# Reordering VectorE's work in the block loop of a window-attention and token-routing layer, and copying the score mask into PSUM with VectorE

### What is the reference?

```python
x = x + attn(ln(x, eps=1e-6))            # windows of 16 tokens, 4 heads, softmax over 16 keys
t = x.reshape(16, 16384, 128)
logits = ln(t, eps=1e-5) @ gate_w.T + gate_b          # 64 experts
probs = softmax(logits, axis=1)                       # over the tokens
vals, idx = top_k(probs, 8)                           # 8 tokens of each expert and image
pooled = sum_k(x[idx] * vals)
rows = gelu(pooled @ weight1) @ weight2               # one row for each expert
t[idx] += rows * vals
```

### Which lines change?

In VectorE's slot the addition that makes `t` (`ps_y + b`) now stands right behind the first statistics, ahead of `mdiff`, `csum` and `nmr`. The tiny variance operations move forward by one place each: `mdiff2` ahead of the transposition, `cvar` ahead of the maximum, and `vareps` ahead of the subtraction. The copy of the mask into `ps_s` leaves ScalarE's slot and stands in VectorE's, right behind the subtraction that reads `ps_s`. VectorE waits once, ahead of the loop, for `mask_sb`.

```diff
--- before.py
+++ after.py
@@ -520,9 +520,6 @@
                             act.wait_ge(v_done, n - XT - 2 + 1)
                         nc.scalar.activation(windows(xnT[(u - XT) % 2]), grouped(ps_x[:, :]), ACT.Copy)\
                             .then_inc(xnT_ready, 1)
-                    if has(SC - 1):
-                        after(act, shifted, n - (SC - 1))
-                        nc.scalar.activation(ps_s[:, :], mask_sb[:, :], ACT.Copy).then_inc(masked, 1)
                     if has(QKV):
                         i = (u - QKV) % 2
                         act.wait_ge(k_done, n - QKV + 1)
@@ -580,6 +577,7 @@
                 dve.wait_ge(base_ready, 1)
                 dve.sem_inc(chunk_kept, 1)
                 dve.wait_ge(consts_set, 4)
+                dve.wait_ge(gwT_ready, 3)
 
                 def step(n, u, has, chunk):
                     i = u % 2
@@ -593,6 +591,12 @@
                         for j in range(J):
                             ins = dve.bn_stats(r[:, j, :], xin[u % 4][:, C * j:C * j + C])
                         ins.then_inc(raw_x_ready, 1)
+                    if has(LN2):
+
+                        dve.wait_ge(xb_ready, n - LN2 + 1)
+                        dve.wait_ge(y_done, n - LN2 + 1)
+                        b = xt[(u - LN2) % 8]
+                        dve.tensor_tensor(b, ps_y[:, :], b, ALU.add).then_inc(t_ready, 1)
                     if ln1 or ln2:
 
                         after(dve, cvar_ready, n)
@@ -618,12 +622,11 @@
                         dve.scalar_tensor_tensor(out=nmr[m][:, lo1:hi1], in0=mean2[m][:, lo1:hi1], scalar=-0.5,
                                                  in1=rstd[m][:, lo1:hi1], op0=ALU.mult, op1=ALU.mult)\
                            .then_inc(nmr_ready, 1)
-                    if has(LN2):
-
-                        dve.wait_ge(xb_ready, n - LN2 + 1)
-                        dve.wait_ge(y_done, n - LN2 + 1)
-                        b = xt[(u - LN2) % 8]
-                        dve.tensor_tensor(b, ps_y[:, :], b, ALU.add).then_inc(t_ready, 1)
+                    if ln1 or ln2:
+                        dve.wait_ge(mdiff_ready, n + 1)
+                        dve.scalar_tensor_tensor(out=mdiff2[:, lo:hi], in0=mdiff[:, lo:hi], scalar=C / 4.0,
+                                                 in1=mdiff[:, lo:hi], op0=ALU.mult, op1=ALU.mult)\
+                           .then_inc(mdiff2_ready, 1)
                     if has(PT):
 
                         k = (u - PT) % 2
@@ -633,10 +636,11 @@
                             dve.wait_ge(pv_done, n - PT - 2 + 1)
                         dve.transpose(pT[k], pr[k]).then_inc(pT_ready, 1)
                     if ln1 or ln2:
-                        dve.wait_ge(mdiff_ready, n + 1)
-                        dve.scalar_tensor_tensor(out=mdiff2[:, lo:hi], in0=mdiff[:, lo:hi], scalar=C / 4.0,
-                                                 in1=mdiff[:, lo:hi], op0=ALU.mult, op1=ALU.mult)\
-                           .then_inc(mdiff2_ready, 1)
+                        dve.wait_ge(csum_ready, n + 1)
+                        dve.wait_ge(mdiff2_ready, n + 1)
+                        after(dve, var_ready, n)
+                        dve.tensor_tensor(cvar[:, lo:hi], mdiff2[:, lo:hi], csum[:, lo:hi], ALU.add)\
+                           .then_inc(cvar_ready, 1)
                     if has(SC):
 
                         k = (u - SC) % 2
@@ -644,11 +648,11 @@
                         dve.wait_ge(scored, n - SC + 1)
                         dve.tensor_reduce(mx[k][:, :], s16, X, ALU.max).then_inc(mx_ready, 1)
                     if ln1 or ln2:
-                        dve.wait_ge(csum_ready, n + 1)
-                        dve.wait_ge(mdiff2_ready, n + 1)
-                        after(dve, var_ready, n)
-                        dve.tensor_tensor(cvar[:, lo:hi], mdiff2[:, lo:hi], csum[:, lo:hi], ALU.add)\
-                           .then_inc(cvar_ready, 1)
+                        dve.wait_ge(cvar_ready, n + 1)
+                        after(dve, rstd_ready, n - 1)
+                        dve.scalar_tensor_tensor(out=vareps[i][:, lo:hi], in0=cvar[:, lo:hi], scalar=1.0 / C,
+                                                 in1=eps8[:, lo:hi], op0=ALU.mult, op1=ALU.add)\
+                           .then_inc(var_ready, 1)
                     if has(SC):
                         dve.wait_ge(mx_ready, n - SC + 1)
                         if has(SC + 2):
@@ -656,12 +660,10 @@
                         dve.tensor_tensor(pr[k].rearrange("p (a m) -> p a m", m=32), s16,
                                           mx[k][:, :].unsqueeze(2).to_broadcast([P, G, 32]), ALU.subtract)\
                            .then_inc(shifted, 1)
-                    if ln1 or ln2:
-                        dve.wait_ge(cvar_ready, n + 1)
-                        after(dve, rstd_ready, n - 1)
-                        dve.scalar_tensor_tensor(out=vareps[i][:, lo:hi], in0=cvar[:, lo:hi], scalar=1.0 / C,
-                                                 in1=eps8[:, lo:hi], op0=ALU.mult, op1=ALU.add)\
-                           .then_inc(var_ready, 1)
+                    if has(SC - 1):
+                        if has(SC):
+                            dve.wait_ge(shifted, n - SC + 1)
+                        dve.tensor_copy(ps_s[:, :], mask_sb[:, :]).then_inc(masked, 1)
                     if u == 4 and chunk is not None:
 
                         dve.wait_ge(l_ready, CH * chunk + CH)
```

### What does the profiler show before the change?

The page is one execution under the profiler, slowest core; times in us unless marked ns, Lnnn a source line. Parts: engine busy times, 40 slices in busy tenths (PEclk is TensorE's granted clock), DMA queues, the critical chain, the costliest instruction groups (busy, mean ns, idle before and its releaser), DMA issues. The chain is left out here.

```text
span 4010.5 us, 155775 instructions
## 1 busy us (share of the span) xinstructions
PE 3700.1 (92%) x52174; PEld 2823.1 (70%) x52174; DVE 3830.4 (96%) x11826; ACT 3351.2 (84%) x7059; POOL 3114.9 (78%) x3747
## 2 busy tenths in 40 slices
PE   8999999999999999999999999999999999994161
PEld 6777777777777777777777777777777777773051
DVE  8999999999999999999999999999999999997795
ACT  7999999999999999999999999999999999993020
POOL 7888788878887788878887888778887888785617
PEclk9999999999999999999999999999999999997585
DMA  4555555555555555555555555555555555563261
GB/s 133 152 149 146 146 154 147 148 147 147 152 149 146 146 150 152 147 146 148 148 150 146 148 151 148 147 146 154 147 148 146 147 151 151 146 178 111 61 235 38
DMA packets 372004, 581.93 MB, mean 145 GB/s; under 512 B 88688, under 2 KB 91312, under 8 KB 371952
## 3 DMA queue, kind: packets, MB, share of 16 engines
q1 hardware_dynamic: 366576, 572.43, 50.3%
q0 software_dynamic: 4096, 8.32, 0.7%
q10 hardware_dynamic: 1280, 0.53, 0.1%
HBM read 173.05 MB, written 138.94 MB: 78 GB/s over the span
## 5 line engine op out<-in xcount | busy, mean ns | idle before, releaser
L325 POOL TENSOR_SCALAR tn<-arena_a,rstd,nmr 128x128 f32<-128x128 f32 x2048 | 899.2, 454 | 251.9 <-DVE nmr L618 251.9
L502 ACT ACTIVATE arena_b<-arena_d,nmr,rstd 128x128 f32<-128x128 f32 x2048 | 848.9, 505 | 101.7 <-DVE nmr L618 101.4
L349 POOL TENSOR_TENSOR rstd<-vareps,minus_half 128x8 f32<-128x8 f32 (+1 forms) x521 | 846.8, 1625 | 82.7 <-DVE vareps L662 37.8
L356 POOL TENSOR_TENSOR arena_c<-arena_c,rc 128x512 f32<-128x512 f32 x512 | 537.3, 1049 | 322.2 <-DVE rc L709 315.7
L337 POOL TENSOR_TENSOR arena_a<-arena_d,bp_sb 128x512 f32<-128x512 f32 x512 | 651.9, 1273 | 60.5 <-POOL tn L325 10.1
L419 PE MATMUL bank<-arena_b,w_sb 128*128 128x512 f32 x1024 | 577.1, 645 | 1.1 <-ACT arena_b L521 1.1
L453 PE MATMUL bank<-wp_sb,oT 128*128 128x128 f32 x4096 | 547.5, 277 | 15.0 <-ACT oT L511 14.5
L412 PE MATMUL bank<-arena_b,arena_c 128*32 128x128 f32 x16384 | 544.8, 273 | 12.7 <-DMA arena_b<-arena_c 12.0
L398 PE MATMUL bank<-arena_a,arena_b 128*32 128x128 f32 x16384 | 544.1, 273 | 2.6 <-ACT bank L525 2.6
L446 PE MATMUL bank<-w_sb,arena_b 128*128 128x128 f32 x4096 | 541.6, 275 | 0.0
L398 PEld LDWEIGHTS bank<-arena_a,arena_b 128*32 128x32 f32 x16384 | 459.0, 110 | 111.3 <-issue 42.6
(11 more groups left out here) (130 smaller groups left out, 7202.6 us busy)
## 6 DMA issues: line engine op xcount, KB each, us to landing
arena_d<-in_x SPq DMA_DIRECT2D x512, 256.0 KB, 3.0
arena_a<-arena_b SPq DMA_DIRECT2D x2048, 64.0 KB, 2.3
arena_b<-arena_c SPq DMA_DIRECT2D x2048, 64.0 KB, 2.0
out<-arena_a SPq DMA_DIRECT2D x512, 256.0 KB, 3.0
w1r<-in_L_ffn_weight SPq DMA_DIRECT2D x64, 256.0 KB, 5.9
w2r<-in_L_ffn_weight SPq DMA_DIRECT2D x64, 256.0 KB, 5.1
arena_a<-out,toku POOLq DMA_INDIRECT x64, 2.5
out<-arena_a,put_u POOLq DMA_INDIRECT x64, 2.3
```

The source lines that it names most:

```text
L325: ins = pool.tensor_scalar(tn[k][:, C * j:C * j + C], t[:, C * j:C * j + C], rstd[i][:, 4 + j:5 + j], nmr[i][:, 4 + j:5 + j], ALU.mult, AL ...
L349: pool.tensor_tensor(rstd[i][:, lo:hi], vareps[i][:, lo:hi], minus_half[:, lo:hi], ALU.pow)\
L356: pool.tensor_tensor(b, b, rc[k][:, :].unsqueeze(2).to_broadcast([P, G, 32]), ALU.mult)\
L502: ins = nc.scalar.activation(xn[i][:, C * j:C * j + C], xin[(u - XN) % 4][:, C * j:C * j + C], ACT.Identity, bias=nmr[i][:, j:j + 1], scal ...
```

### What were the times without the change?

| what | value |
|---|---|
| time, median of 3 runs | 4009.82 us (4008.83 to 4011.53) |
| the profiled execution's own time | 4012.23 us |
| its span in the profile | 4010.5 us |
| busy: TensorE (matmul) | 3700.1 us (92%) |
| busy: VectorE | 3830.4 us (96%) |
| busy: ScalarE | 3351.2 us (84%) |
| busy: GpSimd | 3114.9 us (78%) |
| granted TensorE clock, mean | 0.969 of full speed |
| slots from 1000 to 3000 us | 283, so 7.07 us each, 56.5 us for a chunk of eight |
| VectorE's slots of one chunk (start of the first statistics to the next, from 2015.12 us on) | 6.88, 6.56, 6.39, 6.35, 6.35, 8.53 us, and one of 9.11 us just before them |

### Did it help?

The kernel now needs 5.6% more time.

The changed kernel takes 4234.34 us (median of 4 runs, 4230.07 to 4235.9) against 4010.2 us (4008.83 to 4011.53): a ratio of 1.0557, 95% interval 1.0539 to 1.0576. It is 5.6% slower, where 1.4% faster was forecast. The profiled execution has a span of 4233.0 us.

The account below looks back on a forecast made before the run. GpSimd's loop was to bound plain slots at 6.35 us, with TensorE next at 55.1 us a chunk. Of 1.3 us gained a chunk, 0.9 us times 64 chunks gave 58 us, so 3952 us, range 3920 to 4000.

Parts of the forecast that it names:

- its 0.65 us: VectorE's vareps in a plain slot: 0.81 us, held off by GpSimd's L337, against about 0.16 us free; moving it saves 0.65.
- The mask copy costs 0.60 us: The mask copy added to VectorE's slot: 0.60 us, taken from the spacing of the subtraction of the same size.
- 0.1 us of waiting for the subtraction: VectorE's mask copy waits about 0.1 us for the subtraction; the addition hides another 0.1 us after the statistics.
- the strongest way to slower: Addition beside L356 held off, nmr 0.6 us behind L356: 59 us a chunk, 4170 us; slower in any way 0.10.
- GpSimd's loop of 6.35 us: L325 to the end of L356, 5.92 us, then mdiff and nmr, 0.43 us; earlier vareps saves perhaps 0.05 us.
- plain slots: Slots of the block loop held at GpSimd's 6.35 us, said to gain 0.05 us each.
- the long slots: Two slots where GpSimd has slack, gaining about 0.3 and 0.35 us; the two after them 0.3 and 0.15 us.
- VectorE's own work in a plain slot: VectorE's operations in a plain slot: 6.35 - 0.65 - 0.24 + 0.60 + 0.1 - 0.1, given as 6.05 us.
- A chunk gains 0.9 us: Of the 1.3 us a chunk gains on VectorE, 0.9 us was taken, times 64 chunks: 58 us.
- TensorE's 55.1 us: TensorE stands next after VectorE: its slot of 6.89 us makes 55.1 us a chunk, plus some stall.
- the sum over VectorE's chunk: Gains of plain and long slots added over a chunk: about 1.3 us, from 56.5 to 55.2 us.

### Why was the prediction wrong?

**What made it slower.** The changed kernel took 4234.34 us against 4010.2 us because VectorE waits about 3.7 us each of the 61 times that its loop returns to its head, for its own instructions. With nothing changed but 64 idle instructions (waits that are already fulfilled) ahead of the loop, so that the same loop lies elsewhere in VectorE's program, it took 3962.77 us, 1.3% faster than before the change. The kernel before, with 28 idle instructions put ahead of its loop, took 4409.24 us. In each kernel with this wait the instruction queue moved 330 to 332 packets, in each one without it 25.

**The size of it.** The changed kernel's span is 271.5 us longer than that of the same kernel moved by 64 instructions, and VectorE's idle time shows where: ahead of the first statistics 233.3 us against 32.1 us, ahead of the addition that makes `t` 114.3 against 65.6 us, and ahead of the transposition 24.3 against 4.3 us. The first is the hole itself (224.0 us of it in 61 waits; before the change 20.4 us). The last is a hole of 0.3 us once a round further on in the loop. The middle one, 49 us, is an echo: `nmr`, for which ScalarE and GpSimd wait, comes late, ScalarE makes `oT` late, and TensorE's matmuls of L453, whose result the addition reads, wait 156.6 us for it over the whole span instead of 12.1. TensorE also loses clock behind such a wait. After an idle 1.98 us in the round of the hole at 2023.5 us, the granted clock fell to 0.50, the lower of its two levels (1.2 GHz instead of 2.4), from 2033 to 2035 us, and was back at 1.00 from 2036 us on. The matmuls of L398 took 1.97 us there; at full clock they take 1.06 us:

```profile
2031.19 1.16 PE L453 MATMUL bank<-wp_sb,oT 128*128 128x128 f32 x8 [1.98 <-ACT oT L511]
2033.36 1.97 PE L398 MATMUL bank<-arena_a,arena_b 128*32 128x128 f32 x32
```

From 1000 to 3000 us the granted clock was 0.98 of full speed, and 1.00 in the moved kernel. How much of the echo is late work and how much is clock was not separated.

**Why this place is bad.** The Trainium skill (Runtime: NRT & Kernel Launch, "Instruction fetch mechanics") gives blocks of 256 instructions, two of them kept. All runs fit that, if X instructions stand ahead of the compiled program: the loop before the change (compiled instructions 417 to 708) had no hole, so X is under 60; the changed one (429 to 728) had it, so X is at least 40. With such an X the changed loop touches three blocks, moved by 64 two, and moved by 16 or by 272 three again, and these took 3962.77, 4264.5 and 4289.72 us. X was bounded by the runs, not read. The runs fit other sizes too, among them a boundary every 128 instructions with three such pieces kept; each packet brought 8.2 KB, five for a return, and what each of them held was not found out. So the runs show that the place of the loop decides and that what is fetched again is its instructions; the size and number of the blocks are an inference.

**Step by step.** The forecast was 3952 us, 3920 to 4000.

- "The tiny operation vareps, put ahead of the subtraction and so away from GpSimd's addition, loses its 0.65 us": right in kind. It fell from 836 to 264 ns, so 0.57 us. With the new order alone the kernel took 3927.25 us, 2.2% faster. The Trainium skill (SBUF — State Buffer, "SBUF: two separate sides") says that a VectorE operation with two SBUF inputs and a GpSimd one that reads SBUF exclude each other for a whole instruction. The trace agrees: before the change vareps ended at 2039.72 and GpSimd's addition at 2039.70 us.
- "The mask copy costs 0.60 us, and 0.1 us of waiting for the subtraction": right. With the copy moved to VectorE in the old order, in a good place, the kernel took 4306.76 us, so 0.56 us a slot; in the new order the copy starts 0.71 us behind the subtraction's start, where operations of that size follow at 0.60.
- "The addition, now beside a multiplication on GpSimd (L356), might be held off, the strongest way to slower, 4170 us": did not happen. It took 680 ns after the change, as before it.
- "GpSimd's loop of 6.35 us stays, so plain slots gain only 0.05 us, and the long slots gain 0.3 and 0.35": wrong in its parts. In the kernel moved by 64, slots that were 6.35 us take 6.08 to 6.18, as GpSimd's loop shortened too (its L325 starts 6.15 us apart). One long slot gained 0.2 us (9.11 to 8.93), and the other grew from 8.53 to 9.12 us, as VectorE waits 0.71 us for TensorE in it. VectorE's own work in a plain slot adds up to 6.06 us by the prediction's terms, not 6.05, which changes nothing.
- "A chunk gains 0.9 us, TensorE's 55.1 us standing next": right in total. Moved to a good place, the kernel does 287.5 slots in 2000 us, 55.7 us a chunk, where 55.6 was forecast, TensorE's matmuls are busy 1993 of these 2000 us, and 3962.77 us lie inside the range. As the parts were off both ways, that the total agrees to 0.1 us is partly luck.
- The step that failed, and made the forecast wrong, is the sum over VectorE's chunk, 56.5 us going to 55.2 and, with TensorE, to 55.6. It was made of operations and waits between engines alone, and put the fetching of VectorE's own instructions at nothing: the idle 0.33 us at the loop's head was kept as it was, though the twelve copies ahead of the loop move it and the eight in it stretch it. The hole there grew to 3.67 us, 3.3 us more a round, over three times the 0.9 us gained, and the chunk took 60.2 us.

**What the two parts of the change are worth.** In a well-placed loop the order alone gives 3927.25 us, and order with the copy 3962.77 us, so the copy on VectorE costs 35.5 us. Some 7 us of these are a later start of the first statistics: 8.44 us with the order alone, 11.82 us in the changed kernel, which waits for the mask ahead of the loop, and 15.23 us with the idle instructions as well. Relieving ScalarE bought nothing: with the order alone TensorE stood idle for only 0.4 us in the whole run ahead of the matmuls that read ScalarE's `oT`.

### What carries over to other kernels?

When a change adds instructions to an engine's loop or ahead of it, look at the idle time at the loop's head and at the packets of the instruction queue before judging the change itself; here these two lines of the page pointed to the cause. Try the same loop moved by some tens of idle instructions, and put a known-good order at the bad place, before a reordering is thrown away. Here an unexplained "issue" gap that came once a round of the loop, with packets of the instruction queue in step with it, was the program's own fetching and not a semaphore.

### What did the runs show of the hardware?

Returning to the head of a badly placed loop stopped VectorE for 3.65 to 3.82 us on average over 61 returns, in four kernels, against 0.33 us in a good place, and moved five more packets of 8.2 KB each time. A second hole can follow: in the kernel before moved by 28, and the changed one moved by 16 and by 272, an operation early in the first slot starts 2.12 to 2.14 us behind the restart, after an idle 0.51 to 0.65 us. The changed kernel as it stood has no such hole at that place, only the one of 0.3 us in the middle of the round. Its compiled loop starts at instruction 429, those with 16 or 28 added at 445, so a boundary would be met 16 instructions later in its round, when the next block may already be there; that reading was not tried by itself. For the changed kernel moved by 16 the rows are:

```profile
2037.79 0.87 DVE L594 BATCH_NORM_STATS2 raw<-arena_d 128x6 f32<-128x128 f32 x4 [3.78 <-issue]
2038.58 0.68 DVE L601 TENSOR_TENSOR arena_a<-bank,arena_a 128x512 f32<-128x512 f32 x1
2039.17 0.16 DVE L609 TENSOR_TENSOR mdiff<-raw 128x8 f32<-128x8 f32 x1
2039.25 0.17 DVE L612 TENSOR_TENSOR csum<-raw 128x8 f32<-128x8 f32 x1
2039.93 0.17 DVE L624 SCALAR_TENSOR_TENSOR nmr<-mean,rstd 128x8 f32<-128x8 f32 x1 [0.51 <-issue]
```

Here the second hole delays `nmr`, for which ScalarE and GpSimd wait, and this kernel is 30 us slower than the changed kernel as it stood.
